# Expert stage cut into 32 groups of 256 slots and 7 of 128, with the routing rebuilt on wide 16-bit one-hots

## What was changed

An expert's slots are rounded up to 128 instead of 256. Its pairs of blocks form groups of 256, at positions 0 to 31, and an odd last block forms a group of 128, at positions 32 to 38; in those groups the first product has 128 columns instead of 256, and one half instead of two goes through the second product, gather, transposes and scatter. The pick of the two experts moves from behind into the step of the pipeline that takes in the last tile, and the ranking moves one step forward, right behind that step; the one-hots are 16-bit, eight columns to a step in 8 unrolled steps, and are made on DVE two steps after it, while last parts of the attention are still to be done; and the table carries only signed token numbers. Gates are no longer in the table: a row of 8 gates for each token is stored behind its normed row in `xn_rows`, gathered with it, and picked by a product and a sum on DVE for each group. The first four gathers are issued by GpSimd in the routing's block, straight from the table's indices, before the expert block begins; the groups' expert numbers are computed behind them.

```diff
-NG = (TOK * TOPK + E * (G - 1)) // G
-NB = G // P * NG
+NPAIR, NSING = TOK * TOPK // G, E - 1
+NG = NPAIR + NSING
+NB = 2 * NPAIR + NSING
+HB = NB + NB % 2
...
+        xn_rows = nc.dram_tensor("xn_rows", (TOK + 1, D + E), F32).ap()
...
+        CH, RING = 8, 3
+        hot_pos = [view(stage[m // 2], m % 2 * (CH * P // 2), CH, P, dt=F16) for m in range(RING)]
+        hot_raw = [view(ss, m * (CH * HB // 2), CH, HB, dt=F16) for m in range(2)]
+        hot_blk = [view(pt, m * (CH * HB // 2), CH, HB, dt=F16) for m in range(RING)]
...
+        def route_gates(pool):
+            pool.wait_ge(gates_in, 1)
+            pool.wait_ge(s["ctx_ps"], NT)
+            pool.tensor_tensor(wide, oh1, per_token(sm["g1"]), ALU.mult).then_inc(wide_in, 1)
+            pool.tensor_tensor(wide2, oh2, per_token(sm["g2"]), ALU.mult).then_inc(wide_in, 1)
+            pool.wait_ge(wide_in, 2)
+            pool.tensor_tensor(wide, wide, wide2, ALU.add).then_inc(wide_in, 1)
         def route_values(pool):
-            val = sm["val"].rearrange("p t c v -> p (t c) v")
-            pool.wait_ge(val_in, 1)
-            with pool.Fori(0, NT * TOPK // CH // MB) as i:
-                for m in range(MB):
-                    col = DS(i * (MB * CH) + m * CH, 1)
-                    pool.wait_ge(hot_used, MB * i + m + 1)
-                    pool.wait_ge(hot_in, MB * i + m + 1)
-                    pool.tensor_tensor(blk_vals[m][:, 0, :, :], onehot_blk[m][:, 0:1, :].to_broadcast([P, 2, NB]),
-                                       val[:, col, :].rearrange("p c v -> p (c v)").unsqueeze(2)
-                                       .to_broadcast([P, 2, NB]), ALU.mult).then_inc(vals_in, 1)
+            for i in range(NT * TOPK // CH):
+                tiles = slice(i * CH % NT, i * CH % NT + CH)
+                pool.wait_ge(raw_in, i + 1)
+                if i >= RING:
+                    pool.wait_ge(hot_used, i - RING + 1)
+                pool.tensor_tensor(hot_blk[i % RING], hot_raw[i % 2],
+                                   sm["tok"][:, tiles].unsqueeze(2).to_broadcast([P, CH, HB]), ALU.mult)\
+                    .then_inc(vals_in, 1)
+        def gather_rows(pool, rows, offsets, n):
+            for h in range(len(rows)):
+                pool.indirect_dma_start(out=rows[h], out_offset=None, in_=xn_rows,
+                                        in_offset=bass.IndirectOffsetOnAxis(ap=offsets[:, h:h + 1], axis=0))\
+                    .then_inc(gathered[n], 16)
+        def route_gathers(pool):
+            pool.wait_ge(wide_stored, 32)
+            pool.wait_ge(slots_in, 1)
+            for n, rows in enumerate((xin, xb)):
+                gather_rows(pool, [rows[0][:], rows[1][:]], slot_from[:, 2 * n:2 * n + 2], n)
...
+            last = NT * TOPK - 1
+            for i in range(NT * TOPK // CH):
+                pe.wait_ge(hot_in, i + 1)
+                pe.wait_ge(vals_in, i + 1)
+                for c in range(CH):
+                    n = i * CH + c
+                    ins = pe.matmul(bank[2][:, 0:NB], hot_pos[i % RING][:, c, :], hot_blk[i % RING][:, c, 0:NB],
+                                    start=(n == 0), stop=(n == last))
+                ins.then_inc(mapped if n == last else hot_used, 1)
...
+            then(dve, dve.tensor_tensor_scan(incl.rearrange("p e t -> p (e t)"), reset.rearrange("p e t -> p (e t)"),
+                                             bank[1][:, 0:TE], 0.0, ALU.mult, ALU.add))
+            then(dve, dve.tensor_scalar(counts, incl[:, :, NT - 1], float(P - 1), None, ALU.add))
+            then(dve, dve.tensor_scalar(blocks_i, counts, 7, None, ALU.arith_shift_right))
+            then(dve, dve.tensor_scalar(pairs_i, blocks_i, 1, None, ALU.arith_shift_right))
+            then(dve, dve.tensor_scalar(odd_i, blocks_i, 1, None, ALU.bitwise_and))
+            then(dve, dve.tensor_copy(pairs, pairs_i))
+            then(dve, dve.tensor_copy(odd, odd_i))
+            then(dve, dve.tensor_tensor_scan(pairs_to, sm["one"], pairs, 0.0, ALU.mult, ALU.add))
+            then(dve, dve.tensor_tensor_scan(odd_to, sm["one"], odd, 0.0, ALU.mult, ALU.add))
+            dve.tensor_tensor(rank, bank[0][:, 0:TE].rearrange("p (t e) -> p t e", e=E),
+                              incl.rearrange("p e t -> p t e"), ALU.add)
+            then(dve, dve.tensor_tensor(first_a, pairs_to, pairs, ALU.subtract))
+            then(dve, dve.tensor_scalar(last_2, pairs_to, 2.0, None, ALU.mult))
+            then(dve, dve.tensor_scalar(first_2, first_a, 2.0, None, ALU.mult))
...
+            then(dve, dve.tensor_tensor(step_up, rank, per_expert(split_at), ALU.is_ge))
+            then(dve, dve.tensor_tensor(step_up, step_up, per_expert(jump), ALU.mult))
+            then(dve, dve.scalar_tensor_tensor(out=rank, in0=per_expert(first_a), scalar=float(G), in1=rank,
+                                               op0=ALU.mult, op1=ALU.add))
+            then(dve, dve.tensor_tensor(rank, rank, step_up, ALU.add))
+            then(dve, dve.tensor_tensor(prod, picked, rank.unsqueeze(1).to_broadcast([P, TOPK, NT, E]), ALU.mult))
+            then(dve, dve.tensor_reduce(sm["rk"], prod, AX, ALU.add))
...
-            with dve.Fori(0, NT * TOPK // CH // MB) as i:
-                for m in range(MB):
-                    cols = DS(i * (MB * CH) + m * CH, CH)
-                    dve.wait_ge(hot_used, MB * i + m + 1)
-                    dve.tensor_tensor(onehot_blk[m], blk_iota.unsqueeze(1).to_broadcast([P, CH, NB]),
-                                      sm["blk"][:, cols].unsqueeze(2).to_broadcast([P, CH, NB]), ALU.is_equal)
-                    dve.tensor_tensor(onehot_pos[m], pos_iota.unsqueeze(1).to_broadcast([P, CH, P]),
-                                      sm["pos"][:, cols].unsqueeze(2).to_broadcast([P, CH, P]),
-                                      ALU.is_equal).then_inc(hot_in, 1)
+            dve.wait_ge(s["att_ps"], NT)
+            for i in range(NT * TOPK // CH):
+                k, tiles = i * CH // NT, slice(i * CH % NT, i * CH % NT + CH)
+                if i >= 2:
+                    dve.wait_ge(vals_in, i - 1)
+                dve.tensor_tensor(hot_raw[i % 2], sm["biota"].unsqueeze(1).to_broadcast([P, CH, HB]),
+                                  sm["blk"][:, k, tiles].unsqueeze(2).to_broadcast([P, CH, HB]),
+                                  ALU.is_equal).then_inc(raw_in, 1)
+                if i >= RING:
+                    dve.wait_ge(hot_used, i - RING + 1)
+                dve.tensor_tensor(hot_pos[i % RING], sm["piota"].unsqueeze(1).to_broadcast([P, CH, P]),
+                                  sm["pos"][:, k, tiles].unsqueeze(2).to_broadcast([P, CH, P]),
+                                  ALU.is_equal).then_inc(hot_in, 1)
+        def route_rows(dve):
             dve.wait_ge(s["xnt"], NT)
             for b in range(B):
                 dve.wait_ge(xn_stored[b], 16 * NW)
-            then(dve, dve.tensor_tensor(cmp, incb.unsqueeze(1).to_broadcast([P, NG, E]),
-                                   sm["jiota"].unsqueeze(2).to_broadcast([P, NG, E]), ALU.is_le))
-            then(dve, dve.tensor_reduce(ta[:, 0:NG], cmp, AX, ALU.add))
-            then(dve, dve.tensor_scalar(expert_of, ta[:, 0:NG], float(E - 1), None, ALU.min))
             dve.wait_ge(mapped, 1)
-            table = bank[2][:, 0:2 * NB].rearrange("p (v n) -> p v n", v=2)
-            dve.tensor_copy(slot_gate, table[:, 1, :])
-            then(dve, dve.tensor_scalar(tb, table[:, 0, :], 0.0, sm["pcol"], ALU.is_equal, ALU.mult))
-            then(dve, dve.scalar_tensor_tensor(out=slot_row, in0=table[:, 0, :], scalar=float(TOK), in1=tb,
-                                          op0=ALU.add, op1=ALU.add))
+            table = bank[2][:, 0:NB]
+            dve.tensor_scalar(slot_from, table, float(HALF), None, ALU.add).then_inc(slots_in, 1)
+            then(dve, dve.tensor_copy(tv, table))
...
+                    sp.wait_ge(wide_in, 3)
+                    sp.dma_start(xn_rows[b * (HALF + 1):b * (HALF + 1) + HALF, D:D + E]
+                                 .rearrange("(t p) e -> p t e", p=P), wide[:, b * NW:(b + 1) * NW, :])\
+                        .then_inc(wide_stored, 16)
...
+                def step_or_route(t):
+                    if t.last(0):
+                        route_reset(pool)
+                    if t.last(1):
+                        route_gates(pool)
+                    step(t)
+                steps(pool, step_or_route)
                 route_values(pool)
+                route_gathers(pool)
...
                 def step_or_route(t):
+                    if t.last(2):
+                        route_onehots(dve)
                     step(t)
                     if t.last(0):
-                        route_top2(dve)
-                    if t.last(1):
                         route_slots(dve)
                 steps(dve, step_or_route)
-                route_onehots(dve)
+                route_rows(dve)
...
+        def halves(i, m, ahead=0):
```

(120 more changed lines are left out.)

194 lines of the change are left out of this document (93 added, 101 removed).

## The program it belongs to

```python
xn = _layernorm(x, axis=-1)
x = x + _L0_attn_ref(xn, ...) + _L0_ffn_ref(xn, router_w, expert_w1, expert_w2)

def _L0_ffn_ref(x, router_w, expert_w1, expert_w2):
    xf = x.reshape(-1, D)                       # 4096 x 256
    scores = xf @ router_w.T                    # 8 experts
    top_v, top_i = jax.lax.top_k(scores, 2)
    routing_w = jax.nn.softmax(top_v, axis=-1)
    for e in range(8):
        w_e = jnp.sum(jnp.where(top_i == e, routing_w, 0.0), axis=-1)
        h = jax.nn.gelu(xf @ expert_w1[e].T, approximate=False)   # 256 -> 1024
        out = out + h @ expert_w2[e].T * w_e[:, None]             # 1024 -> 256
```

## Where the time went without the edit

| | |
|---|---|
| Time, median of 3 runs | 798.4 us (798.29 to 799.66) |
| The profiled execution | 798.02 us, span 796.3 us |
| Busy: PE, PE weight load | 706.9 us (89%), 571.9 us (72%) |
| Busy: DVE, ACT, POOL | 477.8, 446.8, 416.7 us |

### One profiled run, no edit

The page is one execution under the profiler, slowest core; times in us unless marked ns, Lnnn a source line. Parts: engine busy times, 40 slices in busy tenths (PEclk is TensorE's granted clock), DMA queues, the critical chain, the costliest instruction groups (busy, mean ns, idle before and its releaser), DMA issues.

```text
span 796.3 us, 23042 instructions
## 1 busy us (share of the span) xinstructions
PE 706.9 (89%) x6860; PEld 571.9 (72%) x6861; DVE 477.8 (60%) x1531; ACT 446.8 (56%) x1268; POOL 416.7 (52%) x442
## 2 busy tenths in 40 slices
PE   0889999999999894658899999999999999999992
PEld 0556666666666662547688888888888888888882
DVE  3899999999989887962244444443344444443332
ACT  2678888888878772545255544444445554444441
POOL 2467666766766662443345444455545544455422
PEclk9999999999999997787899999999999999999997
DMA  5234344334334320002344444444444444444432
GB/s 153 93 108 120 107 123 135 111 115 140 113 111 143 110 62 27 7 7 60 57 74 74 70 74 77 76 79 71 78 77 76 71 69 75 77 78 73 65 39 26
DMA packets 87487, 65.73 MB, mean 83 GB/s; under 512 B 52960, under 2 KB 80864, under 8 KB 87456
## 3 DMA queue, kind: packets, MB, share of 16 engines
q1 hardware_dynamic: 72480, 44.88, 20.9%
q0 software_dynamic: 14976, 20.46, 17.0%
HBM read 36.71 MB, written 18.87 MB: 70 GB/s over the span
## 4 chain that ended last, share of the span: by engine, by line
PE 50%; DMA 2%; issue 1%; SPq 1%; POOL 0%; DVE 0%; ACT 0%; POOLq 0%; DVEq 0%; ACTq 0%
PE bank L383 26%; PE bank L1170 24%; SPq L1084 1%; DMA out<-attn,rows_to 1%; POOL out L1115 0%; DMA xin<-xn_rows,rows_from 0%; DMA stage<-stage 0%; PE bank L1138 0%; DVE stage L1248 0%; DVE stage L1238 0%; ACT stage L1186 0%; ACT stage L1196 0%; DVE attn L1264 0%; POOL xin L1101 0%; DVE rows_from L1234 0%
## 5 line engine op out<-in xcount | busy, mean ns | idle before, releaser
L383 PE MATMUL bank<-stage,w1h 128*128 128x256 f16 x1248 | 211.3, 276 | 5.6 <-DMA stage<-stage 3.8
L383 PE MATMUL bank<-stage,w1l 128*128 128x256 f16 x624 | 172.3, 276 | 0.0
L1170 PE MATMUL bank<-w2h,pt 128*128 x624 | 170.1, 273 | 1.6 <-DVE spare L1255 1.6
L1170 PE MATMUL bank<-w2h,spare 128*128 x624 | 170.1, 273 | 0.0
L1170 PE MATMUL bank<-w2l,pt 128*128 x624 | 170.1, 273 | 0.0
L383 PEld LDWEIGHTS bank<-stage,w1h 128*128 x1248 | 122.8, 99 | 23.8 <-issue 8.2
L1213 ACT ACTIVATE pt<-ss 128x512 f16<-128x512 f32 x78 | 44.8, 621 | 157.0 <-PE bank L1170 91.5
L1115 POOL DMA_INDIRECT out<-res,rows_to x40 | 63.9, 1598 | 104.2 <-DVE res L1264 39.3
L1115 POOL DMA_INDIRECT out<-attn,rows_to x38 | 60.8, 1600 | 93.9 <-DMA out<-attn,rows_to 55.2
L1207 ACT ACTIVATE spare<-bank 128x512 f32<-128x512 f32 x78 | 46.6, 597 | 53.6 <-PE bank L383 50.7
L699 ACT ACTIVATE ss<-ss,negmax 128x256 f32<-128x256 f32 x128 | 63.5, 497 | 17.6 <-DVE negmax L910 17.6
(11 more groups left out here) (213 smaller groups left out, 1711.1 us busy)
## 6 DMA issues: line engine op xcount, KB each, us to landing
stage<-w1c SPq DMA_DIRECT2D x16, 512.0 KB, 3.6
stage<-w2c SPq DMA_DIRECT2D x16, 512.0 KB, 3.6
stage<-stage SPq DMA_TRANSPOSE x296
xin<-x SPq DMA_DIRECT2D x32, 128.0 KB, 2.1
xn_rows<-xn SPq DMA_DIRECT2D x32, 128.0 KB, 1.7
xb<-x SPq DMA_DIRECT2D x32, 128.0 KB, 3.3
out<-res SPq DMA_DIRECT2D x32, 128.0 KB, 3.5
xin<-xn_rows,rows_from POOLq DMA_INDIRECT x40
```

The source lines that it names most:

```text
L383: ins = pe.matmul(dst, lhs(a, k), rhs(c, k), start=(n == 0), stop=(n == len(terms) - 1))
L1170: ins = pe.matmul(bY[h][:, 0:D], (hh, hl)[a][:, f, h * P:(h + 1) * P], (w2h, w2l)[c][:, DS(which * (FC * D) + f * D, D)], start=(f == a == ...
```

## Timing with the edit

Change in run time: -2.8%.

The changed kernel takes 774.18 us (median of 4 runs, 772.42 to 779.02) against 798.35 us for the kernel before (median of 4 as well): the ratio is 0.9718, with a 95% interval of 0.9682 to 0.9754. The profiled executions have spans of 770.7 and 796.3 us. Faster by 24 us, half of what was forecast. The slices of the page show where nothing was won.

A forecast was written before the change was run, and what follows sets the result against it. TensorE was taken to bound the kernel from the routing's end, VectorE in the routing. The terms 29 + 14 + 3 + 4 + 3 - 2 = 51 us, shaded to 48, gave 750 us, range 739 to 764.

The forecast's parts named there:

- the seven half groups: Expert stage: each half group costs 6.3 us (first product 3.7, second 2.62), 4.2 less than a whole one; 29 us in all.
- the one-hots: Routing on VectorE: 16 large instructions instead of 64 take an estimated 16 us, not 30.4; gain 14 us.
- moving the pick under the attention: Before the one-hots: the pick runs under the attention, but VectorE is busy there and the ranking's chain no shorter; 3 us.
- the early gathers: Entry to the expert block: the first gather, issued before the program's step into it, comes 4 us sooner.
- The end: After the last matmul: the last group has one scatter instead of two, 3 us less.
- The 2 us set aside for the gates and the longer code: A loss of 2 us set against the gains, for the gates and the longer unrolled code.
- shaded from 51 to 48: Whole sum: 51 us cut to 48, because an engine that waits at the half groups gives some back.

The follow-up runs named there:

- run 86: Not a follow-up run or kernel: "run" is a verb here, the 128-column matmuls of the changed kernel come 86 ns apart.

## Review

### Why the prediction was wrong

The forecast was 750 us, 48 us faster; 774.18 us was measured, 24 us faster. **What made the kernel faster is the seven half groups: from the first product of the first of them to VectorE's last scaling of a result it took 57.4 us instead of 80.7, 23.3 us less; the other gains and losses nearly cancel.** The direction and this largest gain were right, the gain's size not. What failed first of all is the routing: 14 us for the one-hots, 3 for moving the pick under the attention and 4 for the early gathers were forecast, 21 in all, and the profiles show a loss of 2.4. Two steps carry most of the missing half: the path from the finished table to the expert stage missed by 10.8 us, and the one-hots by 9.5.

**From the table to the expert stage: the early gathers and the expert numbers delay it.** The first gather was to come 4 us sooner ("issued before that step"), and nothing was set against it. That failed. The program has the routing in one block of code and the expert stage in the next, and TensorE and VectorE enter the expert block only after GpSimd has finished the routing's block, and the gathers put about 5 us of issuing there, behind a wait of 4.6 us for the gates' store. So from the table to the first expert matmul it takes 18.1 us instead of 11.3, the only part of the span that grew by more than 0.2 us. With the gathers issued in the expert block again, and the expert numbers computed while they run, that interval was 11.8 us, and the ratio to the kernel before 0.9635 (0.9578 to 0.9692) instead of 0.9718 (0.9682 to 0.9754). VectorE then began its work in the expert block 2.35 us after the table, not 12. Two costs of about the same size are in the 6.8 us. Moving the gathers alone gave 3.1 us back. Moving the 4.5 us of expert numbers off the path gave 3.2 more, and 3.4 when it was done alone; the forecast had no term for this work, though the change moves it from beside the one-hots to the start of the expert block. 0.5 us is left. The first gather itself came 3.7 us after the table instead of 4.3 before, and so 0.6 us sooner, not 4: its last wait is for the gates' store, which SyncE issues only behind an output store that waits for the one-hots. Against the forecast this step is off by 4 + 6.8 = 10.8 us.

**The one-hots: the large instructions were sized right, their neighbour left out.** The step "I estimate 16 us" took VectorE by itself: 0.75 + 1.21 us for two compares, eight times, is 15.7 us. But while GpSimd's product runs, the small compare lasts 1.70 us instead of 0.75, and a step 2.75 us. From the first one-hot to the table it took 24.4 us, 4.5 less than the 28.9 before, where 14 were forecast. With the products moved to ScalarE and nothing else of the work altered, the compares of 576 elements fell to 0.74 us and the interval to 18.3 us. So 6.1 of the missing 9.5 us are VectorE and GpSimd taking turns. The other 3.4 are the forecast's own: it counted 16 us, but even then 2.7 us pass between the last compare and the table, with the last products and matmuls in them, and it started from 30.4 us of VectorE's instructions, which took 28.9 us from the first to the table. The Trainium skill has the rule on the turns in "SBUF — State Buffer", section "Who interferes with whom": a VectorE instruction with two inputs in SBUF contends with a GpSimd instruction that reads SBUF, over a port pair that is an exclusive lock. By that rule, the trace agrees: the compare ends 0.62 us after the end of the product, about its length when alone.

**The pick under the attention gained nothing.** The forecast gave 3 us, although it said that VectorE is busy there. From the same output of the last tiles to the first one-hot it is 25.0 us before and 25.1 after, and VectorE is busy for 21.5 us of it instead of 19.1, with a longer ranking among its work. What the pick's new place is worth without that no run shows.

**The half groups: the mechanism was right, the term too large.** Each was to cost 6.3 us instead of 10.48, for 29 us in all. Five of the seven cost 7.6 us: 4.1 for the first product, taken at 3.7; 2.8 for the second, taken at 2.6; and a gap of 0.66 us between them that was not foreseen. From the first half group's first product to VectorE's last scaling it is 57.4 us, against 80.7 for the same groups before: 23.3 us won, 3.3 a group. The 128-column matmuls run 86 ns apart (4.13 us over 48), though the first 48 of them, behind a whole group, ran 58 ns apart. With all 256 columns kept, the matmuls ran 109 ns apart, the gaps vanished, and a half group cost only 0.3 us more, 7.86 us. So in these groups half the columns do not give half the time: with twice the columns the matmuls came only 23 ns further apart. What sets the 86 ns is then most likely the feeding of weight loads and matmuls to TensorE, and the gap fits the load of the next expert number, which would be hidden only while matmuls are queued ahead of it. Both were inferred, the gap's cause from where it stands and from its vanishing; neither was removed by itself. The Trainium skill, "TensorE: Matmul & The Clock Gate", section "Back-to-back issue gap", gives about 81 ns per matmul for a sustained stream of weight loads and matmuls of 128 columns; the trace agrees, with 86 ns.

**The end** was taken right within 1 us: 10.4 us instead of 12.4 are left after the last scaling, 2 us won where 3 were forecast. The 2 us set aside for the gates and the longer code show nowhere: from the first expert matmul to the first half group it takes 339.6 us, and 340.6 before. From the first expert matmul on, 29 + 3 - 2 = 30 us were forecast, and 26.4 came.

The account of the spans: -0.1 + 4.5 - 6.8 + 26.4 = 24.0 us, and 1.7 us came from the first stage; together the 25.6 us between 796.3 and 770.7, within rounding. The 1.7 us are luck: the change does not shorten that stage, and its end varies by more from profile to profile. The steps missed by 10.8 (from the table on) + 9.5 (one-hots) + 3.1 (pick) + 3.6 (expert stage) = 27.0 us; the 3 us by which the forecast was shaded from 51 to 48 took a little of that back. With both losses of the routing repaired at once (gathers in the expert block, expert numbers beside them, products on ScalarE) the kernel took 762.12 us beside 795.58, ratio 0.9556 (0.9491 to 0.9622), and from the first one-hot to the first expert matmul 28.35 us instead of 42.6.

### What to carry to other kernels

Ahead of a step that all engines take together, ask which engine arrives last: work put there to start sooner can delay all the others, here by about 3 us where 4 were to be won. Price work that moves onto the path as well as work that moves off it: ten small instructions cost another 3 us here. When two-input work of VectorE stands next to two-input work of GpSimd, do not take the longer of the two: here the neighbour made a step of 1.80 us one of 2.75. And when a matmul is made narrower, read the distance of weight load and matmul pairs in a long run of them, since half the columns do not give half the time.

### What the runs showed that was not expected

The first stage has the same code in the changed kernel and four of the six variants (the other two only add constants), and its mark in the last tiles still stands anywhere between 295.6 and 303.3 us in their profiles. That is as large as some of the effects sought, which is why the intervals between marks were compared, and not the spans; the interval from one-hot to table repeats within 0.02 us where its code is the same (24.43 to 24.44 us in five profiles).

While VectorE works on the routing, TensorE's granted clock lies lower than before: a mean of 0.54 between 300 and 363.3 us, near the lower of its two levels (1.2 GHz of 2.4), against 0.76 before between 300 and 362.5. TensorE is busy for 14.5 us of that stretch instead of 32.9.

```profile
300.00:363.30 63.30, 14.47 (x126) 9.53 (x126) 45.11 (x99) 6.45 (x18) 26.80 (x21) 0.54 0.09 17
```

It cost nothing that shows, as the clock is low at the entry to the expert stage in both kernels: the first 24 matmuls there take 4.47 us, and 4.75 before, where 24 such matmuls take 2.6 us later on.
